# Experts stage: key products spread over the rounds, tables scaled later, gates of experts 8 to 31 brought by DMA

## The diff under test

The loop starts the remaining 20 hidden tiles at five per eight rounds, through four banks of PSUM, and applies the values four experts behind. Experts 0 to 7 get their gates by a product as before. For experts 8 to 31 VectorE writes all gate rows, scaled, to SBUF; a DMA stores them to DRAM, and one DMA per expert reads its row back to all 128 partitions, into eight slots. Experts 26 to 31 are rectified and gated by VectorE in one operation, straight from PSUM. Experts 3, 11, 19 and 27 get their low half from VectorE. The ten pieces of weights are split beside every third round from round 2, and no longer every second from round 4. The rotary tables are no longer scaled ahead: the constant factor is in the host's tables, and the per-feature factor is applied in the last layer's products.

```diff
-AHEAD, BEHIND = 12, 3
+AHEAD, BEHIND = 12, 4
+H_BANKS = (6, 7, 0, 1)
+LOW_ON_VECTOR = range(3, NE, 8)
+PE_GATES, GATE_SLOTS, FROM_PSUM = 8, 8, 26
+def hidden_by(x):
+    return min(NE, AHEAD + 5 * (x + 1) // 8)
+def new_hidden(x):
+    return range(hidden_by(x - 1), hidden_by(x))
...
-SPLIT_BESIDE = range(4, 4 + 2 * 10, 2)
+SPLIT_BESIDE = range(2, 2 + 3 * 10, 3)
...
+                sp.wait_ge(rows_ready, 1)
+                sp.dma_start(gates_dram, gate_rows[:]).then_inc(rows_out, 16)
+                sp.wait_ge(rows_out, 16)
+                for x in range(PE_GATES, NE):
+                    slot = x % GATE_SLOTS
+                    if x >= PE_GATES + GATE_SLOTS:
+                        sp.wait_ge(gated, x - GATE_SLOTS + 1)
+                    sp.dma_start(wide_gates[slot][:], gates_dram[x:x + 1].to_broadcast([P, T])).then_inc(gate_here[slot], 16)
...
                 for x in range(NE):
-                    pool.wait_ge(high_ready, x + 1)
-                    nc.gpsimd.tensor_tensor(hg_parts[x % (BEHIND + 1)][:, 1], hg[x % BEHIND][:], hg_parts[x % (BEHIND + 1)][:, 0],
-                                            ALU.subtract).then_inc(low_ready, 1)
+                    if x not in LOW_ON_VECTOR:
+                        pool.wait_ge(high_ready, x + 1)
+                        nc.gpsimd.tensor_tensor(hg_parts[x % (BEHIND + 1)][:, 1], hg[x % BEHIND][:], hg_parts[x % (BEHIND + 1)][:, 0],
+                                                ALU.subtract).then_inc(pool_low, 1)
...
                 for x in range(NE + BEHIND):
-                    if x < NE:
+                    if x < PE_GATES:
                         spread_gates(x)
-                    if x + AHEAD < NE:
-                        hidden(x + AHEAD)
+                    for n in new_hidden(x):
+                        hidden(n)
                     if x >= BEHIND:
                         apply_values(x - BEHIND)
...
                 def rectify(x):
+                    if x >= FROM_PSUM:
+                        return
...
+                nc.vector.tensor_scalar(gate_rows[:], gate_ps, HIDDEN_OVER, None, ALU.mult).then_inc(rows_ready, 1)
                 for x in range(NE):
-                    if x in (8, 16):
-                        c.local[x // 16].scale_tables(dve, c.local_consts)
...
-                    nc.vector.tensor_tensor(hg[x % BEHIND][:], h[x % (AHEAD + 2)][:], g_ps[x % 2], ALU.mult).then_inc(gated, 1)
+                    if x < PE_GATES:
+                        nc.vector.tensor_tensor(hg[x % BEHIND][:], h[x % (AHEAD + 2)][:], g_ps[x % 2], ALU.mult).then_inc(gated, 1)
+                    elif x < FROM_PSUM:
+                        nc.vector.tensor_tensor(hg[x % BEHIND][:], h[x % (AHEAD + 2)][:], wide_gates[x % GATE_SLOTS][:], ALU.mult).then_inc(gated, 1)
+                    else:
+                        nc.vector.scalar_tensor_tensor(out=hg[x % BEHIND][:], in0=h_ps[x % len(H_BANKS)], scalar=0.0,
+                                                       in1=wide_gates[x % GATE_SLOTS][:], op0=ALU.max, op1=ALU.mult).then_inc(gated, 1)
+                    if x - 1 in LOW_ON_VECTOR:
+                        dve.wait_ge(high_ready, x)
+                        nc.vector.tensor_tensor(hg_parts[(x - 1) % (BEHIND + 1)][:, 1], hg[(x - 1) % BEHIND][:],
+                                                hg_parts[(x - 1) % (BEHIND + 1)][:, 0], ALU.subtract).then_inc(vector_low, 1)
...
-                        nc.vector.tensor_tensor(th[i % TH][:, 1], bank[2 * (i % 2) + 1], w.tab[:, 2 * q + 1], ALU.mult)
+                        nc.vector.scalar_tensor_tensor(out=th[i % TH][:, 1], in0=bank[2 * (i % 2) + 1], scalar=w.vec[:, 2 * q + 1:2 * q + 2],
+                                                       in1=consts.tables[:, 2 * q + 1], op0=ALU.mult, op1=ALU.mult)
```

More of the change, by code:

```diff
@@ L898, with lows_before @@
 TOP = 4
-AHEAD, BEHIND = 12, 3
+AHEAD, BEHIND = 12, 4
+H_BANKS = (6, 7, 0, 1)
+LOW_ON_VECTOR = range(3, NE, 8)
+HIDDEN_OVER = HIDDEN_SCALE / (WEIGHT_SCALE * X2_SCALE)
+PE_GATES, GATE_SLOTS, FROM_PSUM = 8, 8, 26
[3 more added lines that the diff above has]
+    return range(hidden_by(x - 1), hidden_by(x))
+def lows_before(x):
+    vector = sum(n in LOW_ON_VECTOR for n in range(x + 1))
+    return x + 1 - vector, vector
 WARM_PRODUCTS = 2
-SPLIT_BESIDE = range(4, 4 + 2 * 10, 2)
+SPLIT_BESIDE = range(2, 2 + 3 * 10, 3)
 def phase_experts(c, d):
@@ L926, in phase_experts @@
         hg_parts = [ph.sb(f"hidden_parts{k}", [P, 2, T], F16) for k in range(BEHIND + 1)]
+        gate_rows = ph.sb("gate_rows", [NE, T])
+        wide_gates = [ph.sb(f"gate_wide{k}", [P, T]) for k in range(GATE_SLOTS)]
+        gates_dram = nc.dram_tensor("gates", (NE, T), F32, kind="Internal").ap()
+        rows_ready, rows_out = ph.sem("p3_gate_rows"), ph.sem("p3_gate_rows_out")
+        gate_here = [ph.sem(f"p3_gate_here{k}") for k in range(GATE_SLOTS)]
         loaded, set_up, affine, x2_ready, x2_high, x2_low, logits, exped, gate_ready, gate_turned, gate_mid, gate_low, chain = (ph.sem(f"p3_{n}") for n in (
             "loaded", "set_up", "affine", "x2_ready", "x2_high", "x2_low", "logits", "exped", "gate", "gate_turned", "gate_mid", "gate_low", "dve_chain"))
-        h_ready, rectified, spread, gated, high_ready, low_ready, used = (ph.sem(f"p3_{n}") for n in (
-            "h_ready", "rectified", "gates_spread", "gated", "hidden_high", "hidden_low", "hidden_used"))
+        h_ready, rectified, spread, gated, high_ready, pool_low, vector_low, used = (ph.sem(f"p3_{n}") for n in (
+            "h_ready", "rectified", "gates_spread", "gated", "hidden_high", "pool_low", "vector_low", "hidden_used"))
         logit_ps = c.bank[4][:, 0:NT * NE].rearrange("p (j e) -> p j e", j=NT)
         gate_ps = c.bank[5][0:NE, :]
-        h_ps, g_ps, out_ps = c.bank[6:8], c.bank[2:4], halves_of(c.bank[4])
+        h_ps, g_ps, out_ps = [c.bank[b] for b in H_BANKS], c.bank[2:4], halves_of(c.bank[4])
         def wide(a):
@@ L965, in hidden @@
                 def hidden(x):
-                    if x >= 2:
-                        pe.wait_ge(rectified, x - 1)
-                    multiply(h_ps[x % 2], c.key_parts, slice(P * x, P * x + P), x2_parts, True, True).then_inc(h_ready, 1)
+                    before = x - len(H_BANKS)
+                    if before >= FROM_PSUM:
+                        pe.wait_ge(gated, before + 1)
+                    elif before >= 0:
+                        pe.wait_ge(rectified, before + 1)
+                    multiply(h_ps[x % len(H_BANKS)], c.key_parts, slice(P * x, P * x + P), x2_parts, True, True).then_inc(h_ready, 1)
                 def spread_gates(x):
@@ L975, in apply_values @@
                 def apply_values(x):
-                    pe.wait_ge(low_ready, x + 1)
+                    if x in LOW_ON_VECTOR:
+                        pe.wait_ge(vector_low, lows_before(x)[1])
+                    else:
+                        pe.wait_ge(pool_low, lows_before(x)[0])
                     multiply(c.bank[4], c.value_parts, slice(P * x, P * x + P), hg_parts[x % (BEHIND + 1)], x == 0, x == NE - 1).then_inc(used, 1)
@@ L1015, in rectify @@
                         act.wait_ge(gated, x - AHEAD - 1)
-                    nc.scalar.activation(h[x % (AHEAD + 2)][:], h_ps[x % 2], ACT.Relu,
-                                         scale=HIDDEN_SCALE / (WEIGHT_SCALE * X2_SCALE)).then_inc(rectified, 1)
+                    nc.scalar.activation(h[x % (AHEAD + 2)][:], h_ps[x % len(H_BANKS)], ACT.Relu,
+                                         scale=(HIDDEN_OVER if x < PE_GATES else 1.0)).then_inc(rectified, 1)
                 def narrow(x):
@@ L1035, in _ @@
                 for x in range(NE):
-                    if x + AHEAD < NE:
-                        rectify(x + AHEAD)
+                    for n in new_hidden(x):
+                        rectify(n)
                     narrow(x)
@@ L1091, in _ @@
                 nc.vector.tensor_tensor(gate_parts[2 * NE:3 * NE, :], rest[:], mid[:], ALU.subtract).then_inc(gate_low, 1)
+                nc.vector.tensor_scalar(gate_rows[:], gate_ps, HIDDEN_OVER, None, ALU.mult).then_inc(rows_ready, 1)
                 for x in range(NE):
-                    if x in (8, 16):
-                        c.local[x // 16].scale_tables(dve, c.local_consts)
-                    dve.wait_ge(rectified, x + 1)
-                    dve.wait_ge(spread, x + 1)
-                    if x >= BEHIND:
-                        dve.wait_ge(low_ready, x - BEHIND + 1)
-                    nc.vector.tensor_tensor(hg[x % BEHIND][:], h[x % (AHEAD + 2)][:], g_ps[x % 2], ALU.mult).then_inc(gated, 1)
+                    if x < FROM_PSUM:
+                        dve.wait_ge(rectified, x + 1)
+                    else:
+                        dve.wait_ge(h_ready, x + 1)
+                    if x < PE_GATES:
+                        dve.wait_ge(spread, x + 1)
+                    else:
+                        dve.wait_ge(gate_here[x % GATE_SLOTS], 16 * (x // GATE_SLOTS))
```

(26 more changed lines are left out.)

## The program it belongs to

```python
x2 = _layernorm(src, ln2_g, ln2_b)
sel = jax.nn.sigmoid(x2 @ sel_w)
scores, idx = jax.lax.top_k(sel, K)                      # K = 4 of E = 32
gate = (jax.nn.one_hot(idx, E, dtype=sel.dtype) * scores[..., None]).sum(-2)
h = jax.nn.relu(jnp.einsum('bsd,edh->bseh', x2, keys))
moe_out = jnp.einsum('bseh,ehd,bse->bsd', h, values, gate)
return src + moe_out
...
q = l2norm(q) * qs                                       # last layer, two rounds of it
k = l2norm(k) * ksc
q, k = rotary_xpos(q, k)                                 # products with cos and sin tables
```

## The kernel as it stood

| quantity | before |
|---|---|
| time, median of 3 runs | 443.61 us (442.5 to 443.72) |
| time of the profiled execution | 443.04 us |
| span of its slowest core | 441.3 us (cores 438.1 to 441.3) |
| TensorE busy in the span | 364.3 us (83%) |
| VectorE busy | 260.5 us (59%) |
| ScalarE busy | 221.9 us (50%) |
| GpSimd busy | 149.2 us (34%) |
| loop over the experts: first gating, last low half done | 199.2 us, 245.58 us |

### One profiled run, no edit

One profiled execution on the slowest core, in us unless ns is written; L12 is line 12 of the kernel. 1 busy time (PEld: TensorE's weight loads), 2 busy tenths in 40 slices (PEclk: granted clock), 3 DMA queues, 4 the chain that ended last, 5 costly groups with the idle time before them and its releaser, 6 DMA issues. The chain is left out here.

```text
span 441.3 us, 5659 instructions; the slowest of 8 cores (438.1 to 441.3 us)
## 1 busy us (share of the span) xinstructions
PE 364.3 (83%) x1990; PEld 163.3 (37%) x1990; DVE 260.5 (59%) x483; ACT 221.9 (50%) x477; POOL 149.2 (34%) x151
## 2 busy tenths in 40 slices
PE   2957669989998989789988685995978887969885
PEld 1621123333333222434432232662436642336642
DVE  0286855775537632366887189754866525767522
ACT  2462024435364565479875365413577353587354
POOL 4024234435310000007779335301854300854210
PEclk9975668989999999899999995578998989998989
DMA  7537950000000000295000000000020000120000
GB/s 186 148 107 166 346 137 0 2 0 1 1 1 0 0 2 0 75 294 208 1 0 0 4 0 0 0 1 0 7 66 14 1 0 1 23 60 4 2 0 24
DMA packets 8125, 20.81 MB, mean 47 GB/s; under 512 B 1392, under 2 KB 4976, under 8 KB 7316
## 3 DMA queue, kind: packets, MB, share of 16 engines
q1 hardware_dynamic: 8096, 20.44, 16.3%
HBM read 16.37 MB, written 2.88 MB: 44 GB/s over the span
## 5 line engine op out<-in xcount | busy, mean ns | idle before, releaser
L729 ACT ACTIVATE probs<-psum 128x512 f32<-128x512 f32 x64 | 38.0, 598 | 56.2 <-PE psum L562 49.4
L821 DVE TENSOR_REDUCE max_wide<-psum 128x1 f32<-128x512 f32 x64 | 41.2, 686 | 30.2 <-PE psum L545 17.5
L954 POOL TENSOR_TENSOR hidden_parts<-hidden_gated,hidden_parts 128x512 f16<-128x512 f32 x32 | 38.7, 1234 | 24.8 <-ACT hidden_parts L1023 24.7
L458 POOL TENSOR_TENSOR rot<-turned_halves 128x512 f32<-128x512 f32 x16 | 20.4, 1292 | 47.5 <-DVE turned_halves L813 47.5
L1958 ACT ACTIVATE l_probs<-psum,l_negmax,l_rq 128x128 f32<-128x128 f32 x64 | 28.6, 461 | 10.4 <-DVE l_negmax L2033 8.3
L535 PE MATMUL psum<-angle_hi,rot_hi 128*128 128x512 f16 x64 | 24.5, 444 | 11.3 <-DVE max_wide L821 7.2
L1101 DVE TENSOR_TENSOR hidden_gated<-hidden,psum 128x512 f32<-128x512 f32 x32 | 21.7, 683 | 11.7 <-PE psum L973 6.2
L464 POOL TENSOR_TENSOR rot_lo<-rot,rot_hi 128x512 f16<-128x512 f32 x16 | 18.3, 1153 | 26.8 <-ACT rot_hi L722 26.8
L560 PE MATMUL psum<-rot_hi,angle_hi 128*128 128x512 f16 x64 | 26.0, 406 | 0.3 <-ACT probs L729 0.2
L1691 POOL TENSOR_TENSOR l_probs<-l_probs,l_prob_inverse 128x256 f32<-128x256 f32 x32 | 19.2, 612 | 20.0 <-DVE l_prob_inverse L2038 20.0
L562 PE MATMUL psum<-rot_hi,angle_lo 128*128 128x512 f16 x64 | 25.8, 403 | 0.0
(11 more groups left out here) (331 smaller groups left out, 860.5 us busy)
## 6 DMA issues: line engine op xcount, KB each, us to landing
l_weights<-in_l_weights SPq DMA_DIRECT2D x2, 2075.5 KB, 18.8
keys<-in_keys SPq DMA_DIRECT2D x1, 2048.0 KB, 12.7
values<-in_values SPq DMA_DIRECT2D x1, 2048.0 KB, 19.2
values<-values SPq DMA_DIRECT2D x14, 128.0 KB, 2.3
l_consts<-in_l_consts SPq DMA_DIRECT2D x1, 1104.0 KB, 9.3
ss_weights<-in_ss_weights SPq DMA_DIRECT2D x1, 812.0 KB
q_slots<-values SPq DMA_DIRECT2D x6, 128.0 KB, 2.0
k_slots<-values SPq DMA_DIRECT2D x6, 128.0 KB, 1.9
```

The lines of the kernel that those rows point to most:

```text
L458: nc.gpsimd.tensor_tensor(rot[:, r], half[:, r // 2, r % 2, 0], half[:, r // 2, r % 2, 1], ALU.add).then_inc(rot_ready, 1)
L729: nc.scalar.activation(probs[j % 2][:, 2 * pair + rr], score_ps[rr], ACT.Exp, scale=SCALE).then_inc(exped, 1)
L821: nc.vector.tensor_reduce(max_wide[:, k, pair, rr, 8:9], rough_ps[rr], AX_X, ALU.max).then_inc(maxed, 1)
L954: nc.gpsimd.tensor_tensor(hg_parts[x % (BEHIND + 1)][:, 1], hg[x % BEHIND][:], hg_parts[x % (BEHIND + 1)][:, 0], ALU.subtract).then_inc(lo ...
```

## On the chip

The kernel now needs 1.0% more time.

The changed kernel is slower: 447.53 us against 443.06 us (medians of six runs each, taken together), ratio 1.0102, 95% interval [1.0072, 1.0132].

A forecast was written before the change was run, and what follows sets the result against it. GpSimd, ending last, was taken to bound the expert loop: its sum rises from 42.5 to 45.8 us, 3.3 us more, less 1 us at the start, giving 445.8 us, slower, 80% range 438 to 451.5 us.

The forecast's parts named there:

- The price of a collision: Loop over the experts: each VectorE operation with two SBUF operands costs GpSimd's row 0.46 us, 2.68 - 2 x 1.11.
- the sum: GpSimd's work in the expert loop: 28 x 1.11 = 31.1 us plus 32 x 0.46 = 14.7 us, 45.8 us against 42.5 before.
- the forecast 8.3: Gatings of experts 8 to 25, both operands in SBUF: 18 disturbances of GpSimd at 0.46 us each.
- the earlier start of 1 us: Start of the expert loop: four banks let the first rounds start about 1 us earlier, as TensorE waits less for ScalarE.
- the arrival of the gates: Before the ninth expert: gates arrive by DMA about when needed, an estimate without a row, so no term.
- The other side that it named: Expert loop: collisions mostly fall into GpSimd's gaps, 0.18 us each, time about 437 us; chance of faster by over 0.3%: 0.35.
- a table product of the last layer: Later stage, after the expert loop: the two table products keep one PSUM operand, so no effect was expected.

## Afterwards

### Why the prediction was right, and where a step missed

**The main cause.** The kernel lost 4.5 us mainly because the gates of experts 8 to 25 became SBUF operands. In these traces a VectorE operation with two SBUF operands and a GpSimd operation that reads SBUF take turns. With those 18 gatings reading their second operand from PSUM (their true gates left out, the DMAs kept), the kernel took 440.36 us, against 447.53 us: 8.2 us by the ratios to the kernel before. One gating went from 1107 to 678 ns, and the stretch from the ninth gating to the last low half, behind the wait for the gates, went from 39.8 to 30.9 us. The rest of the change had brought 6.4 us (437.87 us with all gates by products on TensorE again), so the collisions turned a gain into a loss.

**The price of a collision was near, the sum in part luck.** The prediction read 0.46 us from the kernel before, where a split of weights with two SBUF operands pushed the gatings of two experts from 2 x 1.11 to 2.68 us apart, and put 18 gatings x 0.46 = 8.3 us into its sum. Between such gatings a low half of GpSimd took 1.55 us, 0.44 us above 1.11. Over the loop the price was higher: the stretch behind the ninth gating became about 9 us shorter with the gates in PSUM, 0.5 us for each of the 18. The loop with collisions and no wait took 50.8 us, and the loop with all gates by products 42.6 us. These 8.2 us look like the forecast 8.3, but the second loop has 24 products more on TensorE, worth about 2.7 us by the estimate below, so by the same estimate the collisions alone took 50.8 - 39.9 = 10.9 us there.

Its sum without the 18 gatings is 28 low halves and 14 other collisions, 31.1 + 14 x 0.46 = 37.5 us, against 42.5 us before. That is 5 us less for GpSimd, 6 us with the earlier start of 1 us, and the rest of the change measured 6.4 us. The total agrees, its parts do not: with all gates by products the loop became 3.7 us shorter and began 3.1 us earlier, and its end was set by TensorE, whose products start 0.22 us apart, and not by GpSimd. The estimate of 2.7 us: without a wait the loop took 8.95 us up to the ninth gating, and with the gates in PSUM 30.9 us from there on, 39.9 us together, against 42.6 us.

**The mechanism.** In the changed kernel a gating took 1.59 us while GpSimd worked and 0.68 us while it was idle, with the same operands, so neither the second SBUF read nor the DMAs that write the gates make it slow by themselves. 1.59 is about 1.11 + 0.46: VectorE waits for a low half to end, and GpSimd waits for VectorE; the overlap is an estimate from these lengths. The Trainium skill, page "SBUF — State Buffer", section "Who interferes with whom", states that a VectorE instruction with two SBUF inputs contends with a GpSimd instruction that reads SBUF, and that one with at most one SBUF input, outside the two-port modes, does not. The traces agree: 1.59 us in the one case, 678 ns for the same gatings with one operand in PSUM, while GpSimd made the same 28 low halves.

**The step that failed: the arrival of the gates.** The prediction said that the gates arrive about when the ninth expert needs them, an estimate without a row, and set no term for it. They came late: VectorE idled for 4.3 us in the mean of the cores (2.2 to 6.2 us) before the ninth gating. The store of the gate rows stood behind two loads of 2 MB in the queue and took 10.6 us to land. With one of these loads issued later it took 2.9 us, and the kernel took 445.16 us, 2.3 us less by the ratios. The trace before showed the DMA engines 94% to 100% busy from 185 to 200 us, which a store issued near 193 us had to meet, so that a term for it was called for. These are its stretches (busy time of the five engines, granted clock, share and GB/s of the DMA engines):

```profile
185.00:190.00 5.00, 4.29 (x19) 2.37 (x18) 3.26 (x7) 2.42 (x7) 0.00 (x0) 0.95 0.94 289
190.00:195.00 5.00, 4.92 (x25) 1.82 (x22) 3.75 (x15) 3.83 (x7) 0.00 (x0) 1.00 1.00 277
195.00:200.00 5.00, 4.46 (x20) 1.54 (x19) 2.17 (x4) 3.94 (x8) 0.00 (x0) 1.00 0.98 309
```

**The engine that set the pace, and the start.** The prediction let GpSimd set the end of the loop by a sum of its work. In the changed kernel VectorE set the pace: after the ninth gating it was busy for 37.15 us of 39.8, waits for GpSimd included, while GpSimd had gaps of 1.3 and 1.9 us and took 53.9 us from its first low half to its last, against the 45.8 us of the sum. That is a second, smaller miss. The start of the loop was put at 1 us earlier; the first gating came 2.7 us earlier in the mean of the cores. Of that, 1.3 us lie between the choice of the gates and the first gating, near the forecast, and 1.4 us ahead of the choice, where the change does nothing that we can name.

**The sum.** Rest of the change -6.4 us, gatings +8.2 us, late gates +2.3 us: +4.1 us, against +4.5 us measured; each term is known to about 2 us by the intervals of the ratios. The prediction had -6, +8.3 and 0: +2.3 us, 445.8 us, on the right side but short by about the late gates. The other side that it named, collisions that fall into gaps of GpSimd at 0.18 us each and a time of 437 us, did not come. GpSimd did have gaps, but a collision holds up VectorE as well, and VectorE, which makes GpSimd's input, had none.

**What stays open.** The 1.4 us ahead of the gates' choice. What the 24 products cost TensorE is an estimate across two kernels, not a run of its own. Only the collisions of the gatings were taken away: the ten splits and the four low halves on VectorE still read two SBUF operands in every kernel here, and what they cost in the faster kernels was not measured by itself.

### What to carry to other kernels

Before moving an operand of VectorE from PSUM to SBUF, count the SBUF operands of each operation that runs beside GpSimd, and look in the trace for one that already has two: its length when GpSimd works and when it is idle (here 1.6 and 0.68 us) shows the price on VectorE, and the time from one GpSimd operation to the next (1.55 and 1.11 us) the price on GpSimd. Freeing the engine that sets the pace pays only if the work does not land on two others that then hold each other up: with its work spread evenly and all gate products kept, TensorE needed 42.6 us for the loop, and 24 products fewer, worth about 2.7 us, were bought with about 9 to 11 us of collisions. A small store that others wait for should not be issued behind megabytes of loads that nobody needs yet.

### What had not been expected of the hardware

Here are the stretches of the kernel after on core 6 (busy time by engine, granted clock, DMA share, GB/s), from the first gating to the end of the last low half:

```profile
193.80:209.30 15.50, 12.28 (x55) 4.84 (x53) 7.54 (x11) 8.55 (x17) 8.13 (x7) 1.00 0.69 215
209.30:249.10 39.80, 28.16 (x105) 9.53 (x105) 37.15 (x35) 22.47 (x41) 30.65 (x21) 0.91 0.50 140
```

TensorE's granted clock was 1.00, the upper of its two levels (2.4 GHz), in the first stretch and 0.91 in the mean of the second; in the loop before it was 1.00 throughout. The longest fall came behind the late gate: from 207.5 to 212.5 us TensorE was busy for 0.37 of 5 us, and from 212.5 to 217.5 us the granted clock was 0.50, the lower level (1.2 GHz). On core 5, where the wait for the gate was 3.2 us, the clock stayed at 1.00. The late gate is not all of it: with the load issued later and no wait, core 1 still had 0.79 from 220 to 225 us. The value products of core 6 were recorded at 411 to 415 ns in the mean instead of 379 to 384 ns. VectorE worked without a gap while the clock was low, so we take this for no part of the sum above; no run shows it apart. And a table product of the last layer became 55 ns longer when it took its per-feature factor along: 743 to 748 ns for the form with a scalar operand, against 688 to 689 ns for the plain product of the kernel before. That is 1.8 us of VectorE's time for 32 of them, for which the prediction expected nothing; the gain of 6.4 us for the rest of the change includes whatever it cost.
